# Two heads in each 32-row tile of the heads' bank, waits and tables rewritten, in a two-layer attention kernel on eight cores

## The diff under test

- The product of values and probabilities puts two heads into each 32-row tile. The values lie in memory in slots of 18 with zeros between them; the weights are 18 columns (zeros and one head, or one head and zeros), and four products are added into a tile where two were. The number of products is the same. The heads' bank is 128 columns wide instead of 256: the copy out of it is 128x128, and "fin" has two transposes instead of four.
- Values of the L jobs lie in the memory of those of A, and wait for its products.
- Waits ahead of an instruction stand in another order.
- "first0", "first2" and "first3" are evicted by ScalarE; the norms of K by GpSimd; some transposes (qT for batch 1, nT) by VectorE.
- The placement tables, the order of the transfers, the table of matmuls on zeros (39 units to 24) and the list of shifts by ScalarE (11 to 7) are new.

```diff
     "tensor": {
-        -3: [("first0", "A", 0), ("first1", "A", 0), ("qk", "A", 1), ("first2", "A", 0), ("first3", "A", 0)],
-        -1.5: [("qk", "C", 0)], 0.25: [("v", "C", 1)], 0.5: [("qk", "C", 1)], 1.5: [("v", "A", 1)],
...
+        -3: [("v", "A", 1), ("first0", "A", 0), ("first1", "A", 0), ("first2", "A", 0), ("qk", "A", 1)],
+        -2: [("qk", "C", 0)], -0.75: [("first3", "A", 0), ("v", "A", 0)], 0.5: [("qk", "C", 1)], 1: [("v", "C", 0)],
+        3: [("kT", "K", 1)], 7.25: [("v", "C", 1)], 9.5: [("fin", "A", 0)], 14.5: [("kT", "K", 0)],
...
     "scalar": {
-        -3: [("parts0", "A", 0), ("parts1", "A", 0), ("qk", "A", 1)], -2: [("parts2", "A", 0)], -1: [("qk", "C", 0),
-        ("parts3", "A", 0)], 0.25: [("v", "C", 1)], 1.25: [("qk", "C", 1)], 1.5: [("v", "A", 1)], 4: [("v", "A", 0)],
...
+        -3: [("first0", "A", 0), ("parts0", "A", 0), ("parts1", "A", 0), ("qk", "A", 1)], -2: [("v", "A", 1),
+        ("first2", "A", 0), ("parts2", "A", 0), ("qk", "C", 0), ("first3", "A", 0), ("v", "A", 0)],
+        -1: [("parts3", "A", 0)], 0: [("qk", "C", 1)], 0.5: [("widen", "A", 1)], 3.25: [("v", "C", 0)],
...
     "vector": {
-        -3: [("first0", "A", 0), ("first1", "A", 0), ("parts0", "A", 0), ("identity", "I", 0), ("qk", "A", 1),
-        ("parts1", "A", 0), ("first2", "A", 0), ("first3", "A", 0)], -1: [("parts2", "A", 0), ("qk", "C", 0)],
-        1: [("parts3", "A", 0)], 2: [("stats", "K", 1)], 5: [("qk", "C", 1)], 13: [("fin", "A", 0)],
...
+        -3: [("first1", "A", 0), ("parts0", "A", 0), ("parts1", "A", 0), ("identity", "I", 0), ("qk", "A", 1),
+        ("stats", "K", 1)], -1: [("qk", "C", 0)], 0: [("parts2", "A", 0)], 1: [("parts3", "A", 0), ("qk", "C", 1)],
...
 KEEP_WARM = {
-    ("qT", "Q", 1): 1, ("fc1_0", "N", 1): 3, ("v", "L", 1): 1, ("qk", "C", 1): 2, ("nT", "N", 0): 1,
-    ("fin", "C", 1): 2, ("first3", "A", 0): 1, ("qT", "Q", 0): 4, ("oT", "C", 0): 1, ("qk", "A", 1): 4,
-    ("fc1_1", "N", 0): 1, ("q_1", "L", 1): 2, ("oproj", "L", 1): 2, ("fin", "A", 1): 1, ("v", "C", 1): 4,
-    ("kT", "K", 0): 1, ("fin", "L", 0): 2, ("fc1_0", "N", 0): 1, ("oproj", "C", 1): 2, ("fc1_2", "N", 0): 2,
-    ("k", "L", 1): 1,
+    ("first1", "A", 0): 1, ("ffT", "F", 1): 2, ("v", "L", 1): 2, ("v", "L", 0): 2, ("qT", "Q", 0): 2,
+    ("oT", "C", 0): 2, ("fin", "A", 1): 1, ("fc2", "N", 0): 1, ("first2", "A", 0): 3, ("q_0", "L", 1): 1,
+    ("fin", "L", 0): 3, ("v", "A", 0): 4,
 }
 TRANSFERS = [
-    ("pack", "start"), ("pack", "cross"), ("pack", "second"), ("row", "mask_A0"), ("row", "mask_A1"),
-    ("pack", "values"), ("bias", "A", 0), ("row", "c1"), ("bias", "A", 1), ("bias", "A", 3), ("bias", "A", 2),
-    ("bias", "C", 0), ("stack", "qk", "C", 0), ("bias", "C", 1), ("row", "mask_L0"), ("bias", "C", 2),
...
+    ("pack", "start"), ("bias", "A", 0), ("pack", "second"), ("row", "mask_A0"), ("pack", "values"),
+    ("row", "mask_L1"), ("row", "mask_A1"), ("row", "c1"), ("bias", "A", 1), ("pack", "cross"), ("bias", "A", 2),
+    ("bias", "A", 3), ("bias", "C", 0), ("stack", "qk", "C", 0), ("bias", "C", 1), ("row", "c0"), ("bias", "C", 2),
...
 SHIFTED_BY_SCALAR = [
-    6, 14, 15, 22, 23, 34, 35, 38, 40, 43, 46,
+    15, 19, 20, 23, 28, 43, 46,
 ]
...
                 for part in parts:
-                    n, kt = divmod(part, KT)
-                    g = PAIR * m + n
-                    for j in range(HG):
-                        unit, at = (n * 2 + j // PAIR, j % PAIR) if JOBS[i][0] == "L" else (j, n)
-                        last = pe.matmul(head_bank[32 * j:32 * j + HD + 1, n * P:(n + 1) * P],
-                                         values[job][:, kt, g * HG + j, :], probsT[:, half % N_PROBS, unit, at, kt, :],
-                                         start=kt == 0, stop=kt == KT - 1, skip_group_check=True)
+                    slot, kt = divmod(part, KT)
+                    for tile in range(HG):
+                        n, j = tile // PAIR, PAIR * (tile % PAIR) + slot
+                        unit, at = (PAIR * slot + n, j // PAIR) if JOBS[i][0] == "L" else (j, n)
+                        first = SLOT * (HG * (PAIR * m + n) + j) + (0 if slot else WIDTH)
+                        last = pe.matmul(head_bank[32 * tile:32 * tile + SLOT, 0:P],
+                                         values[job][:, kt, first:first + SLOT], probsT[:, half % N_PROBS, unit, at, kt, :],
+                                         start=part == 0, stop=part == PAIR * KT - 1, skip_group_check=True)
...
-                    last = transposes(out, [headsT[name][:, g, :] for g in range(NG)])
+                    last = transposes(out, [headsT[name][:, m, :] for m in range(HALVES_OF_JOB)])
...
-                act.activation(headsT[jobs[i]][:, groups, :].rearrange("p g q -> p (g q)"),
-                               head_bank[:, 0:PAIR * P], ACT.Copy).then_inc(heads_copied, 1)
+                act.activation(headsT[jobs[i]][:, m, :], head_bank[:, 0:P], ACT.Copy).then_inc(heads_copied, 1)
...
+                elif stage.startswith("first"):
+                    g = int(stage[-1])
+                    source, read = stage_full(act, use)
+                    act.wait_ge(query_bias, 1)
+                    if g >= 2:
+                        act.wait_ge(first_stacks, g - 1)
+                    plain = first_plain[:, g % 2, :]
+                    act.activation(plain[:, QUERIES], source[:, QUERIES], ACT.Identity, bias=column("first_q", g),
+                                   scale=SCALE[k])
+                    act.activation(plain[:, KEYS], source[:, KEYS], ACT.Identity, bias=column("first_k", g))\
+                        .then_inc(read, 1)
...
+                if alone:
+                    operands(use)
```

More of the change, by code:

```diff
@@ L59 @@
 HEADS_BUFFERS = 2
+HALVES_OF_JOB = 2
+WIDTH = HD + 1
+SLOT = PAIR * WIDTH
 ADDED_ON_TENSOR = ("C1", "L0", "L1")
@@ L125 @@
 KEEP_WARM = {
[5 rows of a table removed]
[3 rows of a table added]
 }
 TRANSFERS = [
-    ("pack", "start"), ("pack", "cross"), ("pack", "second"), ("row", "mask_A0"), ("row", "mask_A1"),
-    ("pack", "values"), ("bias", "A", 0), ("row", "c1"), ("bias", "A", 1), ("bias", "A", 3), ("bias", "A", 2),
-    ("bias", "C", 0), ("stack", "qk", "C", 0), ("bias", "C", 1), ("row", "mask_L0"), ("bias", "C", 2),
-    ("bias", "C", 3), ("stack", "qk", "A", 1), ("row", "c0"), ("pack", "late"), ("row", "x0"), ("row", "vectors"),
-    ("row", "x1"), ("stack", "qk", "C", 1), ("pack", "last"), ("stack", "k", "L", 0), ("row", "mask_L1"),
+    ("pack", "start"), ("bias", "A", 0), ("pack", "second"), ("row", "mask_A0"), ("pack", "values"),
+    ("row", "mask_L1"), ("row", "mask_A1"), ("row", "c1"), ("bias", "A", 1), ("pack", "cross"), ("bias", "A", 2),
+    ("bias", "A", 3), ("bias", "C", 0), ("stack", "qk", "C", 0), ("bias", "C", 1), ("row", "c0"), ("bias", "C", 2),
+    ("bias", "C", 3), ("stack", "qk", "A", 1), ("row", "mask_L0"), ("row", "x0"), ("pack", "late"),
+    ("row", "vectors"), ("stack", "qk", "C", 1), ("row", "x1"), ("pack", "last"), ("stack", "k", "L", 0),
     ("stack", "k", "L", 1),
@@ L195, in place @@
     w = u % HALF_UNITS
-    return (w % 2 * PAIR + n, w // 2) if JOBS[u // UNITS][0] == "L" else (w, n)
+    return (PAIR * n + w // 2, w % 2) if JOBS[u // UNITS][0] == "L" else (w, n)
 def head(u, n):
@@ L266, in two_layers @@
             stacks[f"L{b}"] = stacks[f"A{b}"]
-        values = {j: sb(f"values_{j}", [P, KT, H, HD + 1]) for j in jobs}
+        values = {j: sb(f"values_{j}", [P, KT, (H + 1) * SLOT]) for j in jobs if j[0] in "AC"}
+        for b in batches:
+            values[f"L{b}"] = values[f"A{b}"]
         neg_max = {j: sb(f"neg_max_{j}", [P, H]) for j in jobs}
@@ L271, in two_layers @@
         probsT = sb("probsT", [P, N_PROBS, HALF_UNITS, PAIR, KT, P])
-        heads_buffers = [sb(f"headsT{n}", [P, NG, P]) for n in range(HEADS_BUFFERS)]
+        heads_buffers = [sb(f"headsT{n}", [P, HALVES_OF_JOB, P]) for n in range(HEADS_BUFFERS)]
         headsT = {j: heads_buffers[n % HEADS_BUFFERS] for n, j in enumerate(jobs)}
@@ L442, in _ @@
         def _(pe):
-            weighed, beside = [0], [0]
+            weighed, beside, loaded = [0], [0], set()
             def scores(half):
@@ L448, in scores @@
                 groups = range(PAIR * m, PAIR * m + PAIR)
+                if layer == "L" and m == 0:
+                    stage_taken(pe, (f"q_{m}", layer, b))
                 if layer == "A":
-                    if m == 0:
-                        pe.wait_ge(const_steps, 4)
-                        pe.wait_ge(mask_ready[job], 1)
                     for j in range(HG):
@@ L455, in scores @@
                             pe.wait_ge(maxima_ready, PAIR * (HALF_UNITS * (half - 1) + j + 1))
+                        if m == 0 and j == 0:
+                            pe.wait_ge(mask_ready[job], 1)
+                            pe.wait_ge(const_steps, 4)
                         pe.matmul(score_bank[j][:], identity16[:], mask[job][:].unsqueeze(1).broadcast_to([P, PAIR, S]),
@@ L459, in scores @@
```

(157 more changed lines are left out.)

## The computation

```python
# x, ctx: (8, 256, 128); 16 heads of 8; everything in float32
# layer 0
att = mha(x, x, x, bias=fside, mask=m1)                    # job A
out = layernorm(att + x)
att = mha(x, ctx, ctx, bias=attn_2d_bias, mask=None)       # job C
out = layernorm(att + out)
ff  = relu(relu(out @ ff_w1 + b1) @ ff_w2 + b2)            # F
x   = layernorm(ff + out)
# layer 1
q   = layernorm(x) @ q_w ; k, v = layernorm(ctx) @ kv_w    # Q, K
x   = x + softmax(q k^T * scale, masked by m0) v @ proj_w  # job L
x   = x + gelu(layernorm(x) @ fc1_w + b) @ fc2_w + b       # N
# mha(...)[h] = softmax(q_h k_h^T * scale + bias_h, masked) v_h , then @ wo + bo
```

## Baseline

| | |
|---|---|
| median of 3 runs | 103.21 us (102.8 to 104.12) |
| profiled execution, its own time | 103.04 us |
| its span on the slowest core | 101.2 us (cores 98.3 to 101.2) |
| busy: TensorE, weight loads, VectorE, ScalarE, GpSimd | 88%, 66%, 66%, 59%, 52% |
| share of the chain that ended last: PE, DVE, DMA, ACT | 48%, 21%, 10%, 6% |

### Profiler output for the unedited kernel

One profiled execution on the slowest core, in us unless ns is written; L12 is line 12 of the kernel. 1 busy time (PEld: TensorE's weight loads), 2 busy tenths in 40 slices (PEclk: granted clock), 3 DMA queues, 4 the chain that ended last, 5 costly groups with the idle time before them and its releaser, 6 DMA issues.

```text
span 101.2 us, 2731 instructions; the slowest of 8 cores (98.3 to 101.2 us)
## 1 busy us (share of the span) xinstructions
PE 88.5 (88%) x944; PEld 67.2 (66%) x944; DVE 66.5 (66%) x300; ACT 59.9 (59%) x134; POOL 52.6 (52%) x118
## 2 busy tenths in 40 slices
PE   5599986999969989989999999967999689989690
PEld 2276664688757565866878886756866567859580
DVE  2234499599469398998979969986741689502501
ACT  5224558586829483586932978238576448669160
POOL 3002018867679369677968779572430378800200
PEclk9999999999999999999999999999999999999999
DMA  2999992687999799000540000002600000000000
GB/s 56 227 250 229 326 329 92 104 215 163 307 395 377 266 377 394 29 6 0 115 115 0 0 6 0 0 0 60 147 0 6 0 0 3 6 0 0 9 24 26
DMA packets 6749, 11.79 MB, mean 117 GB/s; under 512 B 1232, under 2 KB 4944, under 8 KB 6736
## 3 DMA queue, kind: packets, MB, share of 16 engines
q1 hardware_dynamic: 6736, 11.62, 38.9%
HBM read 8.08 MB, written 0.13 MB: 81 GB/s over the span
## 4 chain that ended last, share of the span: by engine, by line
PE 48%; DVE 21%; DMA 10%; ACT 6%; issue 5%; POOL 4%; SPq 3%; DVEq 0%
DVE shifted L674 10%; PE turn_bank L489 10%; PE head_bank L512 8%; DMA bias_c<-in_bias_cross 7%; PE score_bank L470 3%; ACT probsT L851 3%; PE stage_bank L547 3%; DMA pack_start<-in_pack_start 3%; SPq L425 3%; PE turn_bank L541 3%; PE stage_bank L562 3%; PE stage_bank L617 2%; PE score_bank L622 2%; PE score_bank L456 2%; PE score_bank L562 2%
## 5 line engine op out<-in xcount | busy, mean ns | idle before, releaser
L851 ACT ACTIVATE probsT<-turn_bank 128x512 f32<-128x512 f32 x48 | 27.7, 596 | 12.3 <-PE turn_bank L489 12.1
L489 PE MATMUL turn_bank<-pack_values,shifted 128*128 128x128 f32 x192 | 28.2, 278 | 1.2 <-POOL shifted L970 1.2
L489 PEld LDWEIGHTS turn_bank<-pack_values,shifted 128*128 128x128 f32 x192 | 21.1, 141 | 4.5 <-POOL shifted L970 1.8
L970 POOL TENSOR_SCALAR shifted<-shifted,neg_max_A 128x256 f32<-128x256 f32 x29 | 14.7, 520 | 10.6 <-DVE neg_max_A L674 10.6
L970 POOL TENSOR_SCALAR shifted<-shifted,neg_max_L 128x256 f32<-128x256 f32 x26 | 12.2, 485 | 9.6 <-DVE neg_max_L L674 9.6
L970 POOL TENSOR_SCALAR shifted<-shifted,neg_max_C 128x256 f32<-128x256 f32 x30 | 14.0, 485 | 3.6 <-DVE neg_max_C L674 3.6
L674 DVE CUSTOM_DVE_ANT_0 shifted<-score_bank,bias_a 128x256 f32<-128x256 f32 x32 | 11.7, 418 | 2.9 <-PE score_bank L470 2.9
L674 DVE CUSTOM_DVE_ANT_0 shifted<-score_bank,mask_L 128x256 f32<-128x256 f32 x32 | 11.6, 419 | 2.3 <-PE score_bank L470 2.3
L674 DVE CUSTOM_DVE_ANT_0 shifted<-score_bank,bias_c 128x256 f32<-128x256 f32 x32 | 11.5, 418 | 2.2 <-DMA bias_c<-in_bias_cross 1.3
L868 ACT ACTIVATE headsT<-head_bank 128x256 f32<-128x256 f32 x12 | 4.6, 384 | 4.6 <-PE head_bank L512 4.4
L562 PE MATMUL stage_bank<-zeros 128*128 128x512 bf16 x17 | 6.2, 441 | 0.8 <-DVE qk_parts_C L743 0.8
(11 more groups left out here) (213 smaller groups left out, 169.9 us busy)
## 6 DMA issues: line engine op xcount, KB each, us to landing
bias_a<-in_bias_self SPq DMA_DIRECT2D x4, 512.0 KB, 8.9
bias_c<-in_bias_cross SPq DMA_DIRECT2D x4, 512.0 KB, 7.6
stacks_C<-qk_parts_C SPq DMA_DIRECT2D x8, 192.0 KB, 6.6
stacks_A<-qk_parts_A SPq DMA_DIRECT2D x8, 128.0 KB, 2.6
pack_last<-in_pack_last SPq DMA_DIRECT2D x1, 832.0 KB, 9.1
stacks_A<-qk_parts_A SPq DMA_DIRECT2D x4, 192.0 KB, 6.7
pack_late<-in_pack_late SPq DMA_DIRECT2D x1, 768.0 KB, 8.4
vectors<-in_vectors SPq DMA_DIRECT2D x1, 704.0 KB, 8.2
```

Of the source, the lines that this page charges most:

```text
L489: last = pe.transpose(out[:, at:at + P], shifted[:, u % N_SHIFTED, n, kt * P:(kt + 1) * P], identity)
L851: act.activation(probsT[:, half % N_PROBS, j, :, :, :].rearrange("p n t q -> p (n t q)"), turn_bank[u % T_BANKS][:], ACT.Exp).then_inc(exp ...
L970: pool.tensor_scalar(at, at, -1.0, neg_max[jobs[i]][:, h:h + 1], ALU.mult, ALU.add)\
```

## On the chip

The kernel now needs 3.9% more time.

The changed kernel takes 107.33 us (median of 4 runs) against 103.34 us for the kernel before: a ratio of 1.039, 95% interval 1.034 to 1.045. It is slower by 4.0 us, and the time lies above the range that was given. Medians are over all executions of a kernel; ratios and intervals leave out the single ones that fell into a slower state. The profiled execution took 107.55 us, with a span of 105.8 us on its slowest core; all cores ran with a granted clock of 1.00.

What follows compares the result with a forecast made beforehand. It took TensorE to bound the kernel from about 29 us, 95% busy in most slices. Sum: 103.2 - 2.8 (TensorE work) - 0.7 (tail) + 2.0 (later start) = 101.7 us, range 98.7 to 104.5.

Steps and rivals of the forecast that it cites:

- less work on TensorE: From TensorE's transposes in fin (1.8 us) and matmuls on zeros (2.6 us): 2.8 of 4.4 us counted as gain.
- shorter tail: At the kernel's end: narrower copy, shorter fin and VectorE's eviction of nT, together a gain of 0.7 us.
- later start: At the start: v of A1 waits for pack_values, first scores at 15 to 17 us instead of 13.2; loss 2.0 us.
- the landing on the slowest core: At the start: pack_values had landed at 8.1 us, 160 KB more go ahead; v was expected from about 8.3 us.
- The 18-column products: Products of values and probabilities: as many as before, expected to take the same time.
- the way to a slower time: Slow first projections, bias near 31 us, little TensorE saving on the path: 105.5 us; slower by over 2% had chance 0.12.
- projections at half speed after the wait: At the start, within the slower case: first projections run at half speed after the idle wait (2.90 us for eight).

## Afterwards

### Why the prediction was wrong

The forecast was 101.7 us (98.7 to 104.5), as the sum 103.2 - 2.8 (less work on TensorE) - 0.7 (shorter tail) + 2.0 (later start). Measured were 107.33 us, 5.6 us more. The miss has two halves. The start cost about 4.6 us where 2.0 were counted (2.6 us of the miss), and the gains of 3.5 us came out at some 0.6 (2.9 us of it). This split is an estimate: the first stacks that the start delays were issued 4.6 us later, and the kernel took 4.0 us longer.

- **The main cause.** In the changed kernel the values' projection of the self-attention of batch 1 (called v below) stands first in TensorE's list. TensorE works its list in order, and v needs a pack of weights that landed at 10.3 us on the slowest core, while the projections behind it had all they need at 4.4 us. TensorE sat idle for 6.92 us with the first transposes, scores and maxima of the whole kernel behind that wait. With v alone put behind the first scores, all else as changed, the kernel took 103.12 us, so 4.2 us came back, all of the 4.0 us lost. With v put in front in the kernel before, it took 108.02 us in place of 103.3. The new code with the old tables took 103.59 us, so the two-head tiles and the order of the waits cost nothing that shows.

- **The step that failed first: what a late start costs.** The prediction named this wait. It saw first scores at 15 to 17 us in place of 13.2 and the split of the keys of the cross-attention delayed as much, and then counted only 2.0 of these 2 to 4 us. In the runs a delay of the first scores was passed on in full. With v in front in the kernel before, the pack landed at 8.7 us, near the 8.3 us of the forecast, and still the first scores came at 17.4 us, later by 4.2 us, the stacks of queries and keys of the cross-attention were issued later by 4.2, and the end was later by 4.7 us. Over the kernels run here the time goes with the moment at which SyncE can issue these stacks:

| kernel | stacks issued, us | time, us |
|---|---|---|
| changed, v behind the scores, its pack and that of the cross-attention sent ahead of the bias | 16.39 | 102.1 |
| new code, old tables | 16.80 | 103.6 |
| changed, v behind the scores | 17.00 | 103.1 |
| before | 17.22 | 103.3 |
| changed, the pack that v needs sent ahead of the bias | 19.72 | 104.7 |
| before, v in front | 21.45 | 108.0 |
| changed | 21.79 | 107.3 |

  It does so to within about a microsecond: the time less the issue is 85.0 to 86.8 us. The order of SyncE's list gives a reason: the remaining bias of the cross-attention stands behind these stacks, and the list waits for them. In the kernel before, the chain that ended last runs from VectorE's low parts of the queries and keys (16.53 us) through the issue of the stacks to the landing of the bias (27.40 us); in the changed kernel from 21.01 us to 35.82 us. That this path, and not the late scores themselves, sets the end is read from the chains; no run sent this bias ahead of the stacks.

- **The step that failed second: the landing on the slowest core.** The prediction took the pack to land at 8.3 us, from its landing on one core before (8.1 us) and 160 KB more in front of it. It landed at 10.3 us on the slowest core. Over the eight cores the median moved from 8.6 to 9.1 us only, but the latest from 9.2 to 10.8, and with v in front the slowest cores set the time: the four cores that started v by 8.55 us ended at 101.6 to 103.2 us, the four that started it at 9.82 us or later ended at 103.4 to 105.8. Moving the pack ahead of the 512 KB of bias brought its landing to 7.5 us and the time from 107.3 to 104.7 us.

- **The step that failed third: 2.8 us of gain from less work on TensorE.** The work did go: TensorE was busy 88.5 us before and 84.6 us after, and with the new code alone 86.5 us. That last kernel took 103.59 us against 103.28, ratio 1.001 (0.997 to 1.005), so 2.06 us less of TensorE's work were worth, all in all, less than 0.4 us. The prediction read the busy slices as "TensorE bounds the kernel, at 95% busy in most slices" from 29 us on. That share holds from 30 to 60 us (28.95 of 30 us); behind it TensorE was busy in 34.1 of 41.2 us, 83%. From the issue of the stacks to the end the eight cores of a profile took 83.3 us as their median in the kernel before, 83.2 with the new code alone and 83.3 with v in front. They took 82.3 to 82.9 us in the four kernels with the new tables. So behind the start the whole change is worth 0.4 to 1.0 us, where 3.5 were counted. What takes TensorE's place in each stretch was not isolated. With the start repaired (v behind the scores, its pack and that of the cross-attention sent early) the kernel took 102.06 us, 1.2 us less than before, of which part is an earlier start.

- **What held.** The 18-column products take the time of the 9-column ones (274 ns a record against 273, 32 records in 1.07 us against 1.06). The tail is shorter: from the last copy of heads to the end 8.32 us before, 7.76 us after, 0.6 us where 0.7 were forecast. And the way to a slower time that the prediction spelled out (projections at half speed after the wait, the bias late, little of TensorE's saving on the path: 103.2 + 3.5 - 1.2 = 105.5 us, with a chance of 0.12 for slower by over 2%) comes nearest to what happened. Its two terms measured about 4.6 and 0.6, and the bias landed at 35.8 us on the chain, not near 31.

- **At half speed.** After the idle wait v and the first projections ran slowly: four products took 1.49 us at 11.40 in the changed kernel and 0.82 us at 14.99. The kernel before had the same at its start, eight products in 2.90 us from 4.57, so most of this is not what differs; the same long pieces moved behind the wait. Only v is new among them: it took 1.20 us there and 0.61 us at its old place. The Trainium skill, "TensorE: Matmul & The Clock Gate", Part 1, gives TensorE two levels, 1.2 GHz when it has been idle and 2.4 GHz when busy. The ratio of 1.8 between 1.49 and 0.82 us comes near the two of these levels, though the profile shows a granted clock of 1.00 in this stretch. So the slow level is inferred from the durations here.

### What to carry to other kernels

In an in-order list the first entry that waits for data sets when every later one starts; before moving work forward "to fill idle time", look up when its last operand lands, and on the slowest of the cores, not whether the engine is idle there. At a kernel's start assume no slack: follow the delay through to the transfer list, where a wait for a result holds the loads behind it. And price removed work by what ends the waits, not by the busy share: 2 us less of an engine at 88% were worth under 0.4 us here.

### What was not expected of the hardware

In mid-kernel, behind the stall in which VectorE waits for the bias of C, the granted clock fell on one core of eight. Stretches of 2 us of that core, in the kernel before with v in front (us, busy time and instructions of PE, PEld, DVE, ACT, POOL, then the granted clock, DMA share, GB/s):

```profile
32.00:34.00 2.00, 0.33 (x13) 0.04 (x4) 1.41 (x8) 0.38 (x1) 0.88 (x2) 1.00 0.99 384
34.00:36.00 2.00, 1.89 (x14) 1.67 (x15) 0.88 (x7) 0.01 (x1) 1.26 (x4) 0.51 1.10 401
36.00:38.00 2.00, 2.00 (x13) 2.00 (x12) 2.00 (x13) 1.49 (x3) 2.00 (x6) 0.63 1.07 300
38.00:40.00 2.00, 1.75 (x39) 1.18 (x38) 0.65 (x5) 1.60 (x4) 1.17 (x3) 1.00 0.84 175
```

TensorE was busy 0.33 us of 2, and the granted clock then fell to about half, the 1.2 GHz level, for some 4 us. This core ended at 107.6 us; the other seven ended between 103.3 and 105.7. The same happened on one core in the two kernels with v moved back (mean granted clock 0.983), and there too it was the slowest core, by 1.0 and 0.2 us. The kernel before has the same wait for the bias and showed 1.00 on all cores in its profile. In 5 of 19 other executions of it one core had a mean granted clock of 0.983 or 0.984, and each time this was the core that ended last, at 102.5 to 103.8 us with the others at 101.1 at most. Why the clock falls on one core and not on the others stays open.
